# Half of a turned adjacency matrix is turned and stored in a later stage; input loads reordered; a wait on output stores moved

### What does this kernel compute?

```python
def _lap_mul(A, x):
    d = 1.0 / jnp.sqrt(jnp.sum(A, axis=-1))
    return d[:, None] * (A @ (d[:, None] * x))

# L0
z = leaky_relu(_lap_mul(A, x) @ W1 + b1, 0.1)
sq = jnp.sum(z * z, axis=-1)
d2 = jnp.maximum(sq[:, None] + sq[None, :] - 2.0 * (z @ z.T), 0.0)
S = jnp.exp(-jnp.sqrt(d2 + 1e-10) / 2.0)
S = S kept at the 4 nearest of each row, else 0
x1 = layernorm(x + _lap_mul(S + A, x) @ W2 + b2)
# L1
h = relu(A @ (x1 @ W3) + b3)
h = relu(A @ (h @ W4) + b4)
return layernorm(x1 + h)
```

### Which lines change?

32 of the 64 groups of `adjT` (those at or below the diagonal, but for four diagonal ones) are no longer copied and stored in the first stage: their high part is copied from PSUM, their low part subtracted from PSUM, and they are multiplied at once. In the search these 32 groups of `adj` are read again, one for each block of rows, turned in two halves between pieces of the gram block, copied and stored. The gram block takes six PSUM banks in pieces of 3, 3 and 2. The first loads of `adj` are issued ahead of x and the weights, and x comes in eight parts. In pass 3 the wait for an output store stands before the next write of its buffer and no longer three steps behind its issue.

```diff
+KEPT_OWN = (0, 1, 2, 3)
+LATER = [(c, g) for g in range(NGRP) for c in range(g, NC) if c > g or c not in KEPT_OWN]
+STORES = [(c, t) for c in range(NC) for t in range(NGRP) if (c, TURN_GROUPS[c][t]) not in LATER]
+STORE_NO = {ct: w for w, ct in enumerate(STORES)}
+STORED_BY = [[sum(cc <= c and w % 2 == i for w, (cc, _) in enumerate(STORES)) for i in range(2)] for c in range(NC)]
+def is_later(n):
+    return (n // SUBS, TURN_GROUPS[n // SUBS][n % SUBS // SPG]) in LATER
+def copied_before(n):
+    return sum(not is_later(m) for m in range(n))
...
+        later_in = stream[:, 0, :].rearrange("p (b n) -> p b n", b=2)
+        later_out = stream[:, 1, :].rearrange("p (b n) -> p b n", b=2)
...
-            sp.dma_start(xs[:, :, :], x.rearrange("(b p) d -> p b d", p=P)).then_inc(inputs_in, 16)
-            for i, w in enumerate((w1, w2, w3, w4)):
-                sp.dma_start(w_sb[:, i, :], w).then_inc(inputs_in, 16)
-            for i, b in enumerate((b3, b4)):
-                sp.dma_start(b_col[:, i:i + 1], b.rearrange("(p a) -> p a", a=1)).then_inc(inputs_in, 16)
-            sp.dma_start(b1_all[:, :], b1.partition_broadcast(P)).then_inc(inputs_in, 16)
-            sp.dma_start(b2_all[:, :], b2.partition_broadcast(P)).then_inc(inputs_in, 16)
+            def load_x(c):
+                sp.dma_start(xs[:, c * RB:(c + 1) * RB, :], x[c * CW:(c + 1) * CW, :].rearrange("(b p) d -> p b d", p=P)
+                             ).then_inc(x_in[c], 16)
+            def load_weights():
+                for i, w in enumerate((w1, w2, w3, w4)):
+                    sp.dma_start(w_sb[:, i, :], w).then_inc(weights_in, 16)
+                for i, b in enumerate((b3, b4)):
+                    sp.dma_start(b_col[:, i:i + 1], b.rearrange("(p a) -> p a", a=1)).then_inc(weights_in, 16)
+                sp.dma_start(b1_all[:, :], b1.partition_broadcast(P)).then_inc(weights_in, 16)
+                sp.dma_start(b2_all[:, :], b2.partition_broadcast(P)).then_inc(weights_in, 16)
             for c in range(NC):
                 for i, q in enumerate(TURN_UNITS[c]):
@@ -310,6 +339,9 @@
                         sp.wait_ge(unit_summed, NU * c + (i - 3))
                     src = adj[c * CW:(c + 1) * CW, q * UB * P:(q + 1) * UB * P].rearrange("(r p) j -> p r j", p=P)
                     sp.dma_start(stream[:, i, :].rearrange("p (r j) -> p r j", r=RB), src).then_inc(unit_in[i], 16)
+                load_x(c)
+                if c == WEIGHTS_AT:
+                    load_weights()
...
-                    sp.wait_ge(turned_stored[i], 16 * min(NU * (c + 1), NU * NC))
+                    sp.wait_ge(turned_stored[i], 16 * STORED_BY[c][i])
...
+            def load_later(n):
+                c, grp = LATER[n]
+                src = adj[c * CW:(c + 1) * CW, grp * CW:(grp + 1) * CW].rearrange("(r p) j -> p r j", p=P)
+                sp.dma_start(later_in[:, n % 2, :].rearrange("p (r j) -> p r j", r=RB), src
+                             ).then_inc(later_loaded[n % 2], 16)
+            def store_later(n):
+                c, grp = LATER[n]
+                sp.wait_ge(later_copied, 2 * n + 2 + LATER_FREE)
+                sp.dma_start(adjT[c, :, grp * GW:(grp + 1) * GW], later_out[:, n % 2, :]
+                             ).then_inc(later_stored[n % 2], 16)
+            sp.wait_ge(high_made, REST_SPLIT[0 - NU])
+            sp.wait_ge(low_made, REST_SPLIT[0 - NU])
+            for n in range(2):
+                load_later(n)
+            for n in range(NB):
+                if n + 2 < NB:
+                    sp.wait_ge(later_turned, 2 * n + 2)
+                    load_later(n + 2)
+                store_later(n)
+            sp.wait_ge(later_turned, 2 * NB)
+            for i in range(2):
+                sp.wait_ge(later_stored[i], 16 * (NB // 2))
             for q in range(NU):
-                sp.wait_ge(high_made, REST_SPLIT[q - NU])
-                sp.wait_ge(low_made, REST_SPLIT[q - NU])
...
-                        pe.wait_ge(turned_out, n - 2)
+                        if is_later(n - 3):
+                            pe.wait_ge(low_made, EARLY_NO[n - 3] + 1)
+                        else:
+                            pe.wait_ge(turned_out, copied_before(n - 2))
...
+            def turn_later(k, par, half):
+                if half == 0:
+                    pe.wait_ge(later_loaded[par], 16 * k + 16)
+                pe.wait_ge(later_copied, 4 * k + (2 * par + half + LATER_FREE))
+                for m in range(2):
+                    for r in range(RB):
+                        at = r * CW + (2 * half + m) * P
+                        last = nc.tensor.transpose(ps[:, 6 + m, r * P:(r + 1) * P], later_in[:, par, at:at + P],
+                                                   ident[:, :])
+                last.then_inc(later_turned, 1)
             with pe.Fori(0, NB // 2) as k:
                 for par in range(2):
                     pe.wait_ge(gram_l_made, 2 * k + (par + 1))
                     g_hi, g_lo = high[:, par, 0:P], high[:, par, P:2 * P]
-                    for j in range(NC):
-                        if j % (NC // 2) == 0:
-                            pe.wait_ge(gram_out, 4 * k + (2 * par + j // (NC // 2) + 1))
-                        cols = slice(j * CW, (j + 1) * CW)
-                        mm(ps[:, j, :], g_hi, op_hi[1][:, cols], start=True, stop=False)
-                        mm(ps[:, j, :], g_lo, op_hi[1][:, cols], start=False, stop=False)
-                        mm(ps[:, j, :], g_hi, op_lo[1][:, cols], start=False, stop=False)
-                        last = mm(ps[:, j, :], pick[:, :], sq_row[:, cols], start=False, stop=True)
-                        if j % (NC // 2) == NC // 2 - 1:
-                            last.then_inc(gram_ready, 1)
-            pe.wait_ge(gram_out, 2 * NB + FREE)
+                    for t, (j0, j1) in enumerate(PIECES):
+                        slot = (3 * par + t) % 2 * 3
+                        pe.wait_ge(gram_out, 6 * k + (3 * par + t + 1))
+                        for j in range(j0, j1):
+                            acc = ps[:, slot + j - j0, :]
+                            cols = slice(j * CW, (j + 1) * CW)
+                            mm(acc, g_hi, op_hi[1][:, cols], start=True, stop=False)
+                            mm(acc, g_lo, op_hi[1][:, cols], start=False, stop=False)
+                            mm(acc, g_hi, op_lo[1][:, cols], start=False, stop=False)
+                            last = mm(acc, pick[:, :], sq_row[:, cols], start=False, stop=True)
+                        last.then_inc(gram_ready, 1)
+                        if t < 2:
+                            turn_later(k, par, t)
+            pe.wait_ge(gram_out, 3 * NB + FREE)
...
-                    if s % SPG == 0 and uses:
-                        act.wait_ge(turned_stored[grp % 2], 16 * uses)
-                        split = early_before(n - SPG)
-                        if split:
-                            act.wait_ge(low_made, split)
-                    buf = work[:, grp % 2, s % SPG * SW:(s % SPG + 1) * SW]
-                    act.wait_ge(turned, n + 1)
-                    act_fn(buf.rearrange("p (m i) -> p m i", m=SB), ps[:, 2 + n % 3 * SB:2 + (n % 3 + 1) * SB, :],
-                           ACT.Copy).then_inc(turned_out, 1)
-                    act.wait_ge(turned_out, n + 1)
-                    if s % SPG == SPG - 1:
-                        to = TURN_GROUPS[c][grp] * GW
-                        act.dma_start(adjT[c, :, to:to + GW], work[:, grp % 2, :]).then_inc(turned_stored[grp % 2], 16)
-                    if s in EARLY_AT[c]:
+                    turned_now = ps[:, 2 + n % 3 * SB:2 + (n % 3 + 1) * SB, :]
+                    if is_later(n):
                         m = EARLY_AT[c][s]
+                        act.wait_ge(turned, n + 1)
                         if m >= RING:
                             act.wait_ge(sub_used, m - RING + 1)
-                        act_fn(high[:, m % RING, :], buf, ACT.Copy).then_inc(high_made, 1)
+                        act_fn(high[:, m % RING, :].rearrange("p (m i) -> p m i", m=SB), turned_now, ACT.Copy
+                               ).then_inc(high_made, 1)
+                    else:
+                        w = STORE_NO[c, grp]
+                        if s % SPG == 0 and w >= 2:
+                            act.wait_ge(turned_stored[w % 2], 16 * (w // 2))
+                            cc, tt = STORES[w - 2]
+                            if SPG * tt in EARLY_AT[cc]:
+                                act.wait_ge(low_made, EARLY_AT[cc][SPG * tt + SPG - 1] + 1)
+                        buf = work[:, w % 2, s % SPG * SW:(s % SPG + 1) * SW]
+                        act.wait_ge(turned, n + 1)
+                        act_fn(buf.rearrange("p (m i) -> p m i", m=SB), turned_now, ACT.Copy).then_inc(turned_out, 1)
+                        act.wait_ge(turned_out, copied_before(n + 1))
+                        if s % SPG == SPG - 1:
```

(95 more changed lines are left out.)

### What did one profiled run look like?

How to read it: one execution, slowest core, us unless ns; L and a number is a source line. 1 busy time by engine, 2 the same in 40 slices (tenths; PEclk the granted TensorE clock), 3 DMA queues, 4 the chain that set the end, 5 groups by cost and what they waited for, 6 DMA issues and landing times.

```text
span 1476.0 us, 16637 instructions
## 1 busy us (share of the span) xinstructions
PE 1216.4 (82%) x5630; PEld 943.6 (64%) x5630; DVE 1159.6 (79%) x1092; ACT 906.8 (61%) x1025; POOL 215.6 (15%) x270
## 2 busy tenths in 40 slices
PE   2666676777899798898887569788999999997977
PEld 2555565656688665555544457667778888886866
DVE  3446765677788679999999958678888888896967
ACT  1554565567777544434445558677787877775755
POOL 0000000000000001011111386577720000000000
PEclk9768888898999899999999789899999999999989
DMA  8999899988887200000000768787859999697973
GB/s 314 422 411 383 356 360 354 346 336 314 324 335 277 90 0 0 0 14 0 14 0 14 278 269 327 265 329 269 312 190 354 381 365 375 256 355 289 388 283 137
DMA packets 56384, 372.23 MB, mean 252 GB/s; under 512 B 5904, under 2 KB 14864, under 8 KB 34320
## 3 DMA queue, kind: packets, MB, share of 16 engines
q1 hardware_dynamic: 34640, 291.91, 51.9%
q10 hardware_dynamic: 17600, 71.31, 11.8%
q0 software_dynamic: 4096, 8.40, 1.7%
HBM read 300.29 MB, written 71.30 MB: 252 GB/s over the span
## 4 chain that ended last, share of the span: by engine, by line
PE 27%; DVE 13%; issue 10%; POOL 6%; DMA 4%; ACT 4%; DVEq 0%; ACTq 0%; POOLq 0%
PE ps L435 8%; PE ps L430 8%; PE ps L431 7%; DVE top_val L923 7%; POOL work L1120 6%; DVE top_idx L926 2%; DMA out_x<-tmp_c 2%; DMA work<-scaled_rows,near_idx 2%; DVE low L864 1%; ACT work L766 1%; ACT high L646 1%; ACT stream L700 1%; PE ps L518 1%; PE ps L519 1%; PE ps L520 1%
## 5 line engine op out<-in xcount | busy, mean ns | idle before, releaser
L864 DVE TENSOR_TENSOR low<-stream,high 128x1024 fp32r<-128x1024 f32 x384 | 456.0, 1220 | 66.2 <-ACT high L646 34.3
L646 ACT ACTIVATE high<-stream 128x1024 fp32r<-128x1024 f32 x384 | 400.4, 1057 | 120.1 <-PE ps L435 108.4
L430 PE MATMUL ps<-high,op_hi 128*128 128x512 f32 x768 | 309.1, 403 | 38.3 <-ACT high L646 38.0
L431 PE MATMUL ps<-high,op_lo 128*128 128x512 f32 x768 | 303.3, 395 | 0.0
L435 PE MATMUL ps<-low,op_hi 128*128 128x512 f32 x768 | 242.6, 398 | 33.5 <-DVE low L864 33.5
L405 PE MATMUL ps<-ident,stream 128*128 128x128 f32 x1024 | 157.6, 313 | 70.9 <-ACT work L621 49.0
L621 ACT ACTIVATE work<-ps 128x1024 f32<-128x1024 f32 x128 | 130.4, 1019 | 129.7 <-DMA adjT<-work 115.3
L700 ACT ACTIVATE stream<-ps 128x2048 f32<-128x2048 f32 x64 | 118.3, 1878 | 148.0 <-DVE top_idx L926 108.0
L405 PEld LDWEIGHTS ps<-ident,stream 128*128 128x128 f32 x1024 | 142.6, 164 | 88.4 <-ACT work L621 55.7
L430 PEld LDWEIGHTS ps<-high,op_hi 128*128 128x128 f32 x768 | 146.9, 191 | 71.2 <-ACT high L646 38.3
L435 PEld LDWEIGHTS ps<-low,op_hi 128*128 128x128 f32 x768 | 146.2, 192 | 68.4 <-DVE low L864 38.2
(11 more groups left out here) (109 smaller groups left out, 1217.2 us busy)
## 6 DMA issues: line engine op xcount, KB each, us to landing
stream<-adjT SPq DMA_DIRECT2D x104, 2048.0 KB, 7.9
stream<-in_adj SPq DMA_DIRECT2D x32, 2048.0 KB, 13.9
adjT<-work ACTq DMA_DIRECT2D x64, 1024.0 KB, 8.0
stream<-adjT SPq DMA_DIRECT2D x4, 1024.0 KB, 7.9
scaled_rows<-work ACTq DMA_DIRECT2D x4, 512.0 KB, 3.2
work<-scaled_rows,near_idx POOLq DMA_INDIRECT x128
out_x<-tmp_c ACTq DMA_DIRECT2D x8, 256.0 KB, 3.7
w_sb<-in_L_gnn_W SPq DMA_DIRECT2D x4, 64.0 KB, 3.9
```

The costliest lines, as they stand in the source:

```text
L430: mm(bank(par), op_hi[op][:, cols], a_hi, start=s == 0 and m == 0, stop=False)
L431: mm(bank(par), op_lo[op][:, cols], a_hi, start=False, stop=False)
L646: act_fn(high[:, s % RING, :], stream[:, UNITS[k][s // SPU], (s % SPU) * SW:(s % SPU + 1) * SW], ACT.Copy).then_inc(high_made, 1)
L864: v.tensor_tensor(low[:, s % RING, :], stream[:, UNITS[k][s // SPU], (s % SPU) * SW:(s % SPU + 1) * SW], high_f[:, s % RING, :], ALU.subtr ...
```

### How fast was the old version?

| | |
|---|---|
| time, median of 3 runs | 1490.85 us (1487.66 to 1492.17) |
| profiled execution, its own time / span | 1478.19 us / 1476.0 us |
| mean granted TensorE clock | 0.923 |
| TensorE / VectorE / ScalarE busy in the span | 82% / 79% / 61% |
| DMA moved | 372.23 MB, 252 GB/s over the span |
| reads of `adj` / of `adjT` / stores of `adjT` | 32 x 2 MB / 104 x 2 MB and 4 x 1 MB / 64 x 1 MB |
| VectorE, row sum of one 2 MB unit | 4.41 us (32 of them) |
| VectorE, a low part of 128 x 1024 | 1.22 us |
| ScalarE, a high part / a turned copy of 128 x 1024 | 1.06 us / 1.02 us |
| first stage / rest stage / search | 0 to about 397 / to about 526 / to about 815 us |

### Did it help?

The edit saved 5.6% of the run time.

The changed kernel takes 1402.41 us (median of 4 runs, 1401.26 to 1404.88) beside 1489.26 us before (4 runs, 1481.42 to 1492.17): ratio 0.9436, 95% interval 0.9394 to 0.9477, 87 us less. The forecast was 1443 us in a range of 1418 to 1468.

The account below looks back on a forecast made before the run. The prediction took DMA to bound the old first stage and VectorE the old search, with TensorE bounding the new search. It summed 1490.9 - 65 + 35 - 18 = 1443 us, range 1418 to 1468.

Parts of the forecast that it names:

- First stage: Turning the matrix, up to about 397 us under DMA load: 32 of 64 groups unstored, estimated 330 us, 65 us less.
- Search: Rows of the search: sixteen added transposes make a row 10.1 us on TensorE, 32 times 1.1 us more, +35 us.
- The start of the next pass: Behind the search: the next pass begins some microseconds later, mostly hidden under the gathers; no term in the sum.
- The last pass: Output stores: a wait one chunk later ends waits of 20.7 us on VectorE and 17.2 us on TensorE, -18 us.
- The rest stage: The 73 us following the first stage: run on a full TensorE and stay as they are.

### Why the forecast of 1443 us was too high

The main single cause of the gain of 87 us is that the first stage, which turns the matrix, no longer copies and stores 32 of its 64 groups: with these put back in the first stage, and the two smaller changes kept, the search began 61 us later and the kernel took 1443.8 us in place of 1402.4. So 61 us are won in the first stage, some 20 of them are paid back behind it, and 41 remain. The smaller changes brought the other half: with only the output wait put back the kernel took 1428.6 us, so this wait alone is 26 us, and the loads that lead start the first stage 13 us earlier (by the trace; no run had this change alone).

- **First stage, -65 us forecast: 73 us.** Near in size (61 us by the stores and copies, 12 by the start), in part by luck. The new stage was reckoned well: its late row chunks went over from DMA to TensorE and VectorE, 34 to 39 us a chunk where 34 to 45 were forecast. But the 65 us are a measured 397 us less a reckoned 330, and the ground given, that DMA at 378 GB/s and 44 us a chunk was the limit before, gives only 365 us for the old stage, a gain of 35. The old chunks took 43 to 51 us, though the DMA could go faster: with the same bytes written from the store buffers to another tensor, without ScalarE's copies, it moved 420 GB/s, and the first stage ended only 18 us later than in the changed kernel. ScalarE's copies without the stores cost 15 us, and some 27 us came only from having copies and stores together. With both ScalarE waited 114 us for one of two store buffers, in place of 58; that this is the reason is not shown.
- **Search, +35 us forecast: 2.5 us. This is the step that failed.** With the added transposes a row of the search (one block of 128 rows) was to take 10.1 us on TensorE, against 8.97 on VectorE before. TensorE's need was put at 9.6 us, with 0.5 us more for handovers and dips of the clock. It measured 9.25: eight transposes move TensorE on by 0.80 to 0.88 us, though they are reported 1.04 us long; no handover idles, because ScalarE empties the banks of one piece while TensorE fills those of the next; and the clock rose, from a granted 0.95 to 1.00, that is to its 2.4 GHz level throughout. The other side of the difference was wrong too: 8.97 us is VectorE's row without the work it does between rows. From first to last maximum the old search took 288.2 us for 31 rows, 9.30 us each; VectorE's extra work and the low clock were already in it, and TensorE's longer row runs under them. The new mean is 9.38. The limit is near: with the transposes made twice the row was 11.00 us and the kernel took 1448.4 us.
- **The start of the next pass, forecast as some hidden microseconds: 31.5 us, of which 18 stayed.** The search buffers that carry the groups turned late also held the first half of the next pass's first row chunk. So all 8 MB of that chunk are loaded when the search ends, and the 512 KB store that the gathers wait for goes in at the same time. It landed after 33.7 us where it had taken 3.6, and TensorE stood still for 33 us. With the later loads held back until it had landed, it landed in at most 7.6 us and the kernel took 1388.8 us. The Trainium skill, page "DMA: Bandwidth & Descriptors", section "Queues, rings and completion order", says that a DMA engine takes turns between the queues that have work, and drains a whole packet of several descriptors before it switches. The 33.7 us beside full loads agree with the store having to take turns. That its rows of 512 bytes give it a small part beside the large pieces of the loads is a guess: no run here changed their size.
- **The last pass, -18 us forecast: 26 us.** Moving the wait for an output store gave 21.6 us in the traces and 26 by the medians. The mechanism was right, VectorE standing before an output store that had not landed, and TensorE behind it. The size was read from one execution that had two such waits and was 11 us shorter than the median. With the wait put back, four runs lay between 1422.8 and 1441.5 us.
- **The rest stage, forecast unchanged:** 73 us of a full TensorE before and after, as said.

Against the forecast the traces have 32 us less in the search, 8 less in the first stage and 4 less in the last pass, and 18 more at the next pass's start: 26 of the 41 us. The other 15 or so are no stage of these two traces: the sizes were read from an execution of the kernel before that took 12.7 us less than the 1490.9 us from which the sum started. That it had few of the output waits is a likely reason and is not shown.

### What carries over to other kernels?

A DMA share above 0.9 does not show that DMA is the limit: look at the bytes per second of the best stretch of the same trace (here 417 GB/s beside the 351 of most of the stage), and at who waits for buffers. A limit that is to explain a gain must also give the time of the old stage: this one fell 29 us short of the 394 measured. Before work is moved under an engine that "has room", take the mean distance of its rounds over the whole stage, not the shortest, and the engine's pace from start to start. And a buffer that is taken for new work may have held a prefetch: ask what small transfer will now meet the loads that come later.

### What did the runs show of the hardware that was not expected?

- The 16 DMA engines moved 419 to 422 GB/s for 200 us on end (50 to 250 us of the run with the bytes alone put back) with loads in 4 KB pieces and stores in 8 KB pieces, at a share of 1.02; the old first stage moved 351 GB/s at a share of 0.91 from 100 to 390 us. The page "Perfetto Trace Analysis" of the Trainium skill, section "Roofline", puts the bound of one core's 16 DMA engines at about 435 GB/s; the 422 GB/s here stay under it.
- TensorE's granted clock in the search was 1.00 over 346 us with every transpose made twice, 1.00 with them made once, and 0.95 without them, when TensorE idled about 15% of the time.
- A store of 512 KB landed in 3.2 us by itself, in 7.5 us beside a stream of 228 GB/s, and in 33.7 us beside full loads.
